# Embedding pass of a vision-transformer kernel: images laid out transposed by the host, tokens as three products of float32r parts, two token banks

**Profiler page.** How to read it: one execution, slowest core, us unless ns; L and a number is a source line. 1 busy time by engine, 2 the same in 40 slices (tenths; PEclk the granted TensorE clock), 3 DMA queues, 4 the chain that set the end, 5 groups by cost and what they waited for, 6 DMA issues and landing times. The chain is left out here.

```text
span 5404.5 us, 158350 instructions
## 1 busy us (share of the span) xinstructions
PE 5116.2 (95%) x48951; PEld 4371.9 (81%) x48951; DVE 3311.1 (61%) x9371; ACT 2782.0 (51%) x7044; POOL 1824.6 (34%) x2821
## 2 busy tenths in 40 slices
PE   8999999799999999999979999999999788999987
PEld 7999999777777777777758888888887566778975
DVE  4555555566666666666646666666665787540057
ACT  3444444255555555555535555555554687643445
POOL 2333333333333333333322222222222465431135
PEclk9999999899999999999979999999999897559965
DMA  5666666666666666666646666666664232129977
GB/s 143 173 173 175 174 172 174 147 139 153 150 150 153 152 149 151 153 152 148 153 97 132 131 130 130 133 132 131 130 130 101 72 88 76 58 66 249 276 220 225
DMA packets 701721, 789.04 MB, mean 146 GB/s; under 512 B 362639, under 2 KB 514989, under 8 KB 701646
## 3 DMA queue, kind: packets, MB, share of 16 engines
q1 hardware_dynamic: 701646, 788.10, 61.2%
HBM read 518.50 MB, written 265.72 MB: 145 GB/s over the span
## 5 line engine op out<-in xcount | busy, mean ns | idle before, releaser
L710 DVE TENSOR_REDUCE a_mx<-a_sq 99x2 f32<-99x394 f32 x1536 | 797.7, 561 | 171.8 <-PE a_sq L764 166.3
L710 DVE TENSOR_REDUCE c_mx<-c_sq 99x2 f32<-99x198 f32 (+1 forms) x1536 | 656.2, 462 | 258.8 <-PE c_sq L764 244.5
L662 ACT ACTIVATE a_ex<-a_sk 99x792 f32<-99x792 f32 (+1 forms) x768 | 639.1, 832 | 207.8 <-PE a_sk L794 176.1
L662 ACT ACTIVATE c_ex<-c_sk 99x792 f32<-99x792 f32 (+1 forms) x768 | 511.0, 665 | 330.4 <-PE c_sk L794 225.2
L399 PE MATMUL e_tokp<-e_wmap,e_ptT 128*99 128x192 f32 x3072 | 531.0, 330 | 1.0 <-ACT e_ptT L304 1.0
L399 PEld LDWEIGHTS e_tokp<-e_wmap,e_ptT 128*99 128x99 f32 x3072 | 492.4, 167 | 2.5 <-ACT e_ptT L304 1.3
L764 PE MATMUL a_sq<-a_ks,a_qs 96*99 96x198 bf16 x3072 | 432.1, 256 | 38.5 <-DVE a_vx L694 26.9
L761 PE MATMUL c_sq<-c_maskb,c_identb 99*99 99x198 bf16 x1536 | 381.4, 260 | 39.8 <-DVE c_bout L700 26.3
L794 PE MATMUL a_sk<-a_qs,a_ks 99*99 99x198 bf16 (+1 forms) x3072 | 408.3, 255 | 6.9 <-issue 6.7
L764 PE MATMUL c_sq<-c_ks,c_qs 96*99 96x99 bf16 (+1 forms) x3072 | 413.3, 231 | 0.0
L863 PE MATMUL a_work<-a_hT,a_wqkv 96*96 96x198 f32 x2048 | 390.2, 333 | 4.5 <-DVE a_rest L725 2.5
(11 more groups left out here) (182 smaller groups left out, 11882.8 us busy)
## 6 DMA issues: line engine op xcount, KB each, us to landing
e_patches<-in_x SPq DMA_DIRECT2D x128, 588.0 KB
x_w<-in_fc SPq DMA_DIRECT2D x128, 576.0 KB, 5.9
scr_qk<-e_parts SPq DMA_DIRECT2D x128, 445.5 KB
scr_qk<-a_parts SPq DMA_DIRECT2D x128, 445.5 KB
scr_tv<-e_tv SPq DMA_DIRECT2D x128, 297.0 KB
a_tv<-scr_tv SPq DMA_DIRECT2D x128, 297.0 KB
scr_tv<-a_res SPq DMA_DIRECT2D x128, 297.0 KB
c_tv<-scr_tv SPq DMA_DIRECT2D x128, 297.0 KB
```

The costliest lines, as they stand in the source:

```text
L662: nc.scalar.activation(to, of, ACT.Exp).then_inc(exped.sem, 1)
L710: nc.vector.reduce_max(mx[:, b2.parity, qt, h:h + 2], sq[f % 2][:, :, 0:width], AX.X).then_inc(maxed.sem, 1)
```

**Old kernel.**

| | before |
|---|---|
| median of 3 runs | 5408.99 us |
| profiled execution, its own time | 5406.55 us |
| its span | 5404.5 us |
| mean granted clock of TensorE over the span | 0.931 |
| busy: TensorE / VectorE / ScalarE / GpSimd | 95% / 61% / 51% / 34% |

**Reference program.**

```python
patches = images.reshape(n, N_PATCHES ** 2, INPUT_D)          # n x 196 x 768
tokens = jnp.einsum('npi,di->npd', patches, W_map) + b_map    # n x 196 x 192
cls = jnp.broadcast_to(class_token[None], (n, 1, HIDDEN_D))
tokens = jnp.concatenate([cls, tokens], axis=1)
tokens = tokens + positional_embeddings(SEQ, HIDDEN_D)[None]
mean = jnp.mean(tokens, axis=(-2, -1), keepdims=True)
var = jnp.var(tokens, axis=(-2, -1), keepdims=True)
x = (tokens - mean) / jnp.sqrt(var + LN_EPS) * ln_w + ln_b
...                                                            # q, k, v of x, attention, ...
```

**Change tried.** The host lays each image out as 128 x 6 x 198 (the place of the class token is a column of zeros), so the transposes of the patches and their copies go. ScalarE copies the whole image to float32r (`image_hi`); the difference to the image (`image_lo`) is taken by VectorE for the first four of six blocks and by GpSimd for the last two. The weights are split in the same way once, ahead of the loop. The tokens are high x low + low x high + high x high, 36 products instead of 12. `tokp` has two buffers, and `vp` no longer shares a bank with `xtp`.

```diff
+READY1 = 9
+SPLIT = 4
...
-        patches = m.sb("e_patches", [PT, R, 2, INPUT])
+        images = m.sb("e_images", [128, R, KC, SP])
         wmap = m.sb("e_wmap", [128, KC, D])
+        wmap_hi = m.sb("e_wmap_hi", [128, KC, D], F32R)
+        wmap_lo = m.sb("e_wmap_lo", [128, KC, D], F32R)
...
-        ptT = m.sb("e_ptT", [128, 2, KC, SP])
+        image_hi = m.sb("e_image_hi", [128, 2, KC, SP], F32R)
+        image_lo = m.sb("e_image_lo", [128, 2, KC, SP], F32R)
...
-        tpp = [m.ps(f"e_tp{i}", [128, 2, PATCHES]) for i in range(3)]
-        tokp = m.ps("e_tokp", [TT, 2, D])
+        tokp = [m.ps(f"e_tokp{i}", [TT, 2, D]) for i in range(2)]
...
-        vp = xtp[0:TT, 0:2 * D].rearrange("p (t d) -> p t d", t=2)
+        vp = m.ps("e_vp", [TT, 2, D])
... sync
-                    sp.wait_ge(turned.sem, turned.at(c - 4))
-                    sp.dma_start(patches[:, c.place], A["x"][c.number].rearrange("(t p) i -> p t i", t=2)).then_inc(loaded.of(c), 16)
+                    sp.wait_ge(image_low_v.sem, image_low_v.at(c - 4))
+                    sp.wait_ge(image_low_p.sem, image_low_p.at(c - 4))
+                    sp.dma_start(images[:, c.place], A["x"][c.number]).then_inc(loaded.of(c), 16)
... gpsimd, first in its step
+                if c.inside(n):
+                    pool.wait_ge(image_high.sem, image_high.at(c))
+                    pool.wait_ge(embedded.sem, embedded.at(c - 2))
+                    m.hold(pool)
+                    pool.tensor_tensor(image_lo[:, u, SPLIT:KC], images[:, c.place, SPLIT:KC],
+                                       image_hi[:, u, SPLIT:KC].bitcast(F32), ALU.subtract).then_inc(image_low_p.sem, 1)
... scalar
                 if c.inside(n):
-                    for i in range(2):
-                        act.wait_ge(turned.sem, turned.at(c, i + 1))
-                        nc.scalar.copy(ptT[:, u, 2 * i:2 * i + 2, 1:1 + PATCHES], tpp[i][:]).then_inc(turned_a.sem, 1)
+                    act.wait_ge(loaded.of(c), loaded.at(c))
+                    act.wait_ge(embedded.sem, embedded.at(c - 2))
+                    nc.scalar.copy(image_hi[:, u], images[:, c.place]).then_inc(image_high.sem, 1)
... vector, ahead of the loop
-            nc.vector.memset(ptT[:], 0.0).then_inc(ready, 1)
+            nc.vector.tensor_copy(wmap_hi[:], wmap[:]).then_inc(ready, 1)
+            dve.wait_ge(ready, 1)
+            nc.vector.tensor_tensor(wmap_lo[:], wmap[:], wmap_hi[:].bitcast(F32), ALU.subtract).then_inc(ready, 1)
... vector, in the step
-                if c.inside(n):
-                    dve.wait_ge(turned.sem, turned.at(c, 3))
-                    nc.vector.tensor_copy(ptT[:, u, 4:6, 1:1 + PATCHES], tpp[2][:]).then_inc(turned_v.sem, 1)
...
                     nc.vector.scalar_tensor_tensor(out=xn[:, w], in0=xc[:, w], scalar=st[:, w, 5:6], in1=lnb[:],
                                                    op0=ALU.mult, op1=ALU.add).then_inc(normed.sem, 1)
+                if c.inside(n):
+                    dve.wait_ge(image_high.sem, image_high.at(c))
+                    dve.wait_ge(embedded.sem, embedded.at(c - 2))
+                    nc.vector.tensor_tensor(image_lo[:, u, 0:SPLIT], images[:, c.place, 0:SPLIT],
+                                            image_hi[:, u, 0:SPLIT].bitcast(F32), ALU.subtract).then_inc(image_low_v.sem, 1)
... tensor
-                    pe.wait_ge(turned_a.sem, turned_a.at(b1))
-                    pe.wait_ge(turned_v.sem, turned_v.at(b1))
-                    pe.wait_ge(tokens.sem, tokens.at(b1 - 1))
-                    for t in range(2):
-                        for k in range(KC):
-                            mm = nc.tensor.matmul(tokp[:, t], ptT[:, w, k, t * TT:(t + 1) * TT], wmap[:, k],
-                                                  start=(k == 0), stop=(k == KC - 1))
+                    pe.wait_ge(image_low_v.sem, image_low_v.at(b1))
+                    pe.wait_ge(image_low_p.sem, image_low_p.at(b1))
+                    pe.wait_ge(tokens.sem, tokens.at(b1 - 2))
+                    for t in range(2):
+                        for i, (of, by) in enumerate(((image_hi, wmap_lo), (image_lo, wmap_hi), (image_hi, wmap_hi))):
+                            for k in range(KC):
+                                mm = nc.tensor.matmul(tokp[w][:, t], of[:, w, k, t * TT:(t + 1) * TT], by[:, k],
+                                                      start=(i == 0 and k == 0), stop=(i == 2 and k == KC - 1))
                     mm.then_inc(embedded.sem, 1)
                 if b2.inside(n):
                     pe.wait_ge(normed.sem, normed.at(b2))
-                    pe.wait_ge(v_copied.sem, v_copied.at(b2 - 1))
+                    pe.wait_ge(x_copied.sem, x_copied.at(b2 - 1))
...
-                if c.inside(n):
-                    pe.wait_ge(loaded.of(c), loaded.at(c))
-                    ...                                # twelve transposes of the patches into tpp
+                    pe.wait_ge(v_copied.sem, v_copied.at(b2 - 1))   # now ahead of the v products
... host
+    turned = np.zeros((x.shape[0], KC, 128, SP), np.float32)
+    turned[..., 1:SEQ] = np.ascontiguousarray(x).reshape(x.shape[0], PATCHES, KC, 128).transpose(0, 2, 3, 1)
...
-        "x": np.ascontiguousarray(x).reshape(x.shape[0], PATCHES, INPUT),
+        "x": np.ascontiguousarray(turned.transpose(0, 2, 1, 3)),
```

More of the change, by code:

```diff
@@ L24 @@
 BF16 = mybir.dt.bfloat16
+F32R = mybir.dt.float32r
 ALU = mybir.AluOpType
@@ L51 @@
 LN_EPS = 1e-5
-READY1 = 8
+READY1 = 9
+SPLIT = 4
 MASKED = -3e38
@@ L210, in embed_pass @@
         loaded = m.transfers("e_loaded")
-        turned = m.event("e_turned", 3)
-        turned_a = m.event("e_turned_a", 2)
-        turned_v = m.event("e_turned_v", 1)
+        image_high = m.event("e_image_high")
+        image_low_v = m.event("e_image_low_v")
+        image_low_p = m.event("e_image_low_p")
         embedded = m.event("e_embedded")
@@ L268, in _ @@
         def _(pool):
-            for e in (middle, low):
+            for e in (middle, low, image_low_p):
                 e.seed(pool)
@@ L288, in _ @@
         def _(act):
-            for e in (turned_a, squares, std, x_copied, high):
+            for e in (image_high, squares, std, x_copied, high):
                 e.seed(act)
@@ L325, in _ @@
         def _(dve):
-            for e in (turned_v, tokens, mean_s, rstd, centred, normed, v_copied, left):
+            for e in (image_low_v, tokens, mean_s, rstd, centred, normed, v_copied, left):
                 e.seed(dve)
             dve.wait_ge(const, 16 * 7)
-            nc.vector.memset(ptT[:], 0.0).then_inc(ready, 1)
+            nc.vector.tensor_copy(wmap_hi[:], wmap[:]).then_inc(ready, 1)
+            dve.wait_ge(ready, 1)
+            nc.vector.tensor_tensor(wmap_lo[:], wmap[:], wmap_hi[:].bitcast(F32), ALU.subtract).then_inc(ready, 1)
             nc.vector.memset(xT[CH:CH + 1], 1.0).then_inc(ready, 1)
@@ L348, in step @@
                     dve.wait_ge(stored.of(b - 4), stored.at(b - 4))
-                    nc.vector.scalar_tensor_tensor(out=tv[:, b.place, 0], in0=tokp[:], scalar=1.0, in1=posb[:],
+                    nc.vector.scalar_tensor_tensor(out=tv[:, b.place, 0], in0=tokp[w][:], scalar=1.0, in1=posb[:],
                                                    op0=ALU.mult, op1=ALU.add,
                                                    accum_out=st[:, w, 0:1]).then_inc(tokens.sem, 1)
-                if c.inside(n):
-                    dve.wait_ge(turned.sem, turned.at(c, 3))
-                    nc.vector.tensor_copy(ptT[:, u, 4:6, 1:1 + PATCHES], tpp[2][:]).then_inc(turned_v.sem, 1)
                 if b.inside(n):
@@ L369, in step @@
                     dve.wait_ge(v_done.sem, v_done.at(b2))
-                    nc.vector.tensor_copy(tv[:, b2.place, 1], vp).then_inc(v_copied.sem, 1)
+                    nc.vector.tensor_copy(tv[:, b2.place, 1], vp[:]).then_inc(v_copied.sem, 1)
                 if b.inside(n):
@@ L381, in _ @@
         def _(pe):
-            for e in (turned, embedded, mean_p, var_p, x_turned, q_done, k_done, v_done):
+            for e in (embedded, mean_p, var_p, x_turned, q_done, k_done, v_done):
                 e.seed(pe)
```

**Estimate beforehand.** The loop through VectorE's program order bounds the embedding pass: 6.1 + 1.5 + 3.6 = 11.2 us an image, 3.4 us more than before, times 128 = 430 us, giving 5850 us, range 5650 to 6400.

**Outcome.** Change in run time: +13.9%.

| | before | after |
|---|---|---|
| median | 5376.18 us (10 runs, 5343.81 to 5510.43) | 6126.81 us (10 runs, 6113.24 to 6137.12) |
| ratio | | 1.139, 95% interval 1.135 to 1.144 |
| profiled execution: time, span | 5406.55, 5404.5 us | 6121.71, 6119.8 us |
| mean granted clock over the span | 0.931 | 0.848 |

The change makes the kernel 14% slower.

The account below looks back on a forecast made before the run.

Parts of the forecast that it names:

- the loop closes: Embedding pass: VectorE makes its low half of the next image after normalizing the present one, and the next products wait for it.
- TensorE's own work: Embedding pass: about 6.1 us an image after the change, below the 7.85 us of before.
- the price of the products: Embedding pass: 36 float32r instructions, 3.5 us at the single-instruction transposes' price or 6.2 at a float32 instruction's; 3.6 used.
- the later passes keep their time: Passes after the embedding: untouched by the change, so the forecast adds nothing for them.
- The normalization ends 6.1 us after its own image's products: Embedding pass, VectorE: e_xn ended 6.1 us after its image's products before the change; kept at 6.1.
- The new ScalarE copy: Embedding pass: 1188 columns, standing about where two copies and a VectorE copy stood, so the 6.1 us is kept.
- VectorE's subtraction: Embedding pass, behind the normalization: 792 columns, 1.1 us at e_tv's rate or 2.1 at e_xn's; 1.5 taken.
- the falling clock: TensorE: a clock that falls because it now idles would add to the upward cases of about 6170 and 6970 us.

**Why the prediction was right, and where its sum was off.**

The main cause of the slowdown is the place of VectorE's part of the subtraction, last in its step. That gives a loop: token products, mean, squares, variance, normalization of image c-1, then the low half of image c, then the token products of image c. With the subtraction moved to the place behind the centring, and nothing else changed, the embedding pass ended at 979 us in place of 1626 (1029 before the change), and the kernel took 5488 us in place of 6127.

- The prediction said: the loop closes, TensorE's own work no longer sets the pace, the kernel goes from 5409 to 5850 us, within 5650 to 6400. The mechanism was right and the time, 6127 us, lies in the range, but two steps did not hold: the price of the products, and that the later passes keep their time.
- The normalization ends 6.1 us after its own image's products: measured 6.1 us. The new ScalarE copy (1.18 us) stands where two copies stood and moved nothing.
- VectorE's subtraction was put at 1.5 us, between two rates. It takes 0.97 us.
- The products were put at 3.6 us, by the row of the single-instruction transposes. That is about their price at the full clock (3.4 us with the subtraction moved), but in the changed kernel they took 5.6 us on the mean, the period of 12.55 us less 7.0 outside them. This is the term that was mis-sized: TensorE idled 3.5 us ahead of them, the granted clock over the pass was 0.77, and six products took 1.00 us instead of 0.54. With nine matmuls that nothing reads put into that wait the clock was 1.00, the products took 3.45 us, the pass ended at 1359 us and the kernel took 5865 us. The prediction named the falling clock only as something that might add.
- The period came out at 12.55 us where 11.2 was predicted, so the embedding pass grew by 597 us and not by 430. The error is as small as that because two pull against each other: 0.6 us too much outside the products (7.6, measured 7.0) and 2.0 us too little in them. That the kernel with the added matmuls comes so near to the predicted 5850 us is chance as well: its embedding pass grew by 330 us, 100 less than predicted, and its routing pass by 136.
- "The later passes are untouched" was the step that failed outright: their code is, their time is not. In the two profiled executions the routing pass took 841 us in place of 703, because TensorE's clock was 0.50 from 103 us after its start to its end, where before it had stood at 1.00 for 297 us. This makes 138 us of the 715 between the two. The kernel before falls to 0.50 in this pass too, and its mean granted clock moves between 0.90 and 0.96 from run to run, so the 138 us hold for this pair of executions. With two more filler matmuls in each routing step, on top of the early subtraction, the clock held and the pass took 596 us, the kernel 5242.
- Taken together, the change (images transposed by the host, float32r parts, two banks) is itself a gain for the embedding pass, about 50 us once the loop is gone; the loop costs 647 us, of them 267 by the clock; and a lower clock in a pass that nobody changed costs 138 more. What ties the last to the change is open: a larger input alone, in the kernel before, did not do it (5456 us beside 5446).

The Trainium skill, page "TensorE: Matmul & The Clock Gate", section "Part 1: The HAM clock gate", says that the clock has two levels, 1.2 and 2.4 GHz, set by how busy the engine has been. The trace agrees on the levels: six products take 1.00 us at one and 0.54 at the other. How busy the profile shows the engine does not settle the level here: in the routing pass TensorE was busy for 585 of 600 us at 0.50.

**What to carry to other kernels.**

In a software pipeline, follow each new operand through the program order of the engine that makes it: an instruction put last in a step waits for everything ahead of it, and if another engine's next step begins with it, two images that could overlap run one after the other. A wait on TensorE can cost twice, once as idle time and once as slow matmuls behind it: a wait of 3.5 us in each image did so here, while two waits of about 0.4 us each left the clock at 1.00. Price the work behind a long wait at both clocks. And cut the span by passes, also those that were not changed, before a difference is put down to the pass that was.

**What the runs showed of the hardware.**

- A float32r product of 128 x 99 by 192 columns takes 0.089 us at the full clock and 0.167 at the half (six in 0.54 and 1.00 us), against two instructions of 0.172 us for float32; three float32r products thus cost less than one float32 product (0.27 against 0.34 us).
- The routing pass can run for hundreds of microseconds at either clock: TensorE 82% busy at 1.00, or 97.5% busy at 0.50, where it becomes the bottleneck and yet stays slow (585 of 600 us busy, clock 0.50 throughout).
- VectorE and GpSimd hold each other up. GpSimd's first cast of an image takes 0.51 us; the second, begun while VectorE normalizes, took 0.84 before the change and takes 1.73 after it, where VectorE's subtraction follows at once: both times it ends 0.37 us after VectorE's last instruction. VectorE's normalization (e_xn) takes 0.62 us at the least and 1.04 at the median. And GpSimd's part of the subtraction takes 1.70 us in place of 1.02 when VectorE's part, begun 0.17 us earlier, runs too. The Trainium skill, page "SBUF — State Buffer", section "SBUF: two separate sides", says that the port pair shared by the two is an exclusive lock for a whole instruction. The trace agrees, but for 0.13 us: GpSimd's part ends 0.89 us after VectorE's, of the 1.02 that it takes alone.
